# A graph-sum and expert kernel: the histogram of the edge sort as products of two-digit one-hots, the run list filled along with the first loads, and the first chunk ranked ahead of the run addresses

## What was changed

The bin number is split in two digits, `bin >> 3` (13 values) and `bin & 7` (8 values). For eight columns at a time a one-hot of the high digit (13 x 8) and one of the low digit (8 x 8) are made, both with the column as innermost index, and TensorE multiplies one by the other, contracting over the partitions, into a tile of 104 x 64 for each chunk. VectorE keeps the entries where both columns are the same one and adds them up; eight transposes then turn the counts into the former layout. ScalarE makes the bf16 copies of the digits and bins. The zero fill of `runs_out` waits only for its memset, and the first load of `x` comes ahead of the wait for the tables. The one-hot of chunk 0 and its ranking stand ahead of the 28 compares that make the run addresses, on VectorE and on TensorE alike. The functions `start_chunk`, `rank`, `count` and `count_rank` are moved and, but for the count in a wait, unchanged. `P` is 128, `QCOLS` 392, `QOCT` 49, `HIGHS` 13, `CHAINS` 8, `HC` 104, `LC` 64, `QCH` 7.

```diff
+        highs = flat[:, highs_at:highs_at + QOCT * HIGHS * CHAINS].bitcast(BF16)\
+            .rearrange("p (s g h c) -> p s g h c", s=2, g=QOCT, h=HIGHS)
+        lows_at = highs_at + QOCT * HIGHS * CHAINS
+        lows = flat[:, lows_at:lows_at + QOCT * CHAINS * CHAINS].bitcast(BF16)\
+            .rearrange("p (s g l c) -> p s g l c", s=2, g=QOCT, l=CHAINS)
...
-            sp.wait_ge(s_zero, 2)
+            sp.wait_ge(s_zero, 1)
             fill_grid = runs_out.rearrange("(p t) w -> p (t w)", p=P)
             for k in range(FILLS):
                 sp.dma_start(fill_grid[:, k * FILLW:(k + 1) * FILLW], fill).then_inc(s_fill, 16)
 
             sp.dma_start(h_rows[0:1, :], fill[0:1, 0:D]).then_inc(s_fill, 16)
...
-                         empty[:, :, :].rearrange("p t d -> p (t d)")).then_inc(s_zeroed, 16)
...
-            sp.wait_ge(s_tables, 1)
             sp.wait_ge(s_cast, 6)
             load_nodes(0)
+            sp.wait_ge(s_zero, 2)
+            sp.dma_start(expert_in[ZERO_AT:ZERO_AT + EROWS, :].rearrange("(p t) d -> p (t d)", p=P),
+                         empty[:, :, :].rearrange("p t d -> p (t d)")).then_inc(s_zeroed, 16)
+            sp.wait_ge(s_tables, 1)
             node_tiles(0)
...
+            for q in range(QUARTERS):
+                pe.wait_ge(s_quarter, q + 1)
+                for jj in range(QCH):
+                    j = q * QCH + jj
+                    at = j % 8 * LC
+                    for g in range(CHUNK // CHAINS):
+                        o = jj * (CHUNK // CHAINS) + g
+                        last = mm(bank[j // 8][0:HC, at:at + LC], highs[:, q % 2, o].rearrange("p h c -> p (h c)"),
+                                  lows[:, q % 2, o].rearrange("p l c -> p (l c)"),
+                                  start=g == 0, stop=g == CHUNK // CHAINS - 1, skip_group_check=True)
+                last.then_inc(s_hist, 1)
+            pe.wait_ge(s_diag, 2)
+            for l in range(CHAINS):
+                last = nc.tensor.transpose(bank[4 + l // 4][0:CROWS, l % 4 * HC:(l % 4 + 1) * HC], by_digit[:, l, :],
+                                           ident[0:HC, 0:HC])
+            last.then_inc(s_turned, 1)
             pe.wait_ge(s_b1, 16)
             nc.tensor.transpose(bank[7][:, 0:EXPERTS * KH], b1_rows[:, :], ident[0:EXPERTS * KH, 0:EXPERTS * KH])\
                 .then_inc(s_b1T, 1)
-
-
-            for j in range(NCH):
-                pe.wait_ge(s_hot, j + 1)
-                for g in range(GRPS):
-                    last = mm(counts(g % 2), seen[:, P - 1 - j:2 * P - 1 - j], hist_hot[j % 2][:, g],
-                              start=j == 0 and g < 2, stop=j == NCH - 1 and g >= GRPS - 2, skip_group_check=True)
-                last.then_inc(s_hist, 1)
...
+            pe.wait_ge(s_base, 1)
...
+            start_chunk(0)
+            rank(0)
+            rank(1)
+            for g in range(GRPS - 2):
+                count_rank(0, g)
...
-            start_chunk(0)
-            rank(0)
-            rank(1)
-            for g in range(GRPS - 2):
-                count_rank(0, g)
...
+            for q in range(QUARTERS):
+                cols = slice(q * QCOLS, (q + 1) * QCOLS)
+                act.wait_ge(s_bins, 3 * q + 3)
+                for to, of in ((high16, high_i), (low16, low_i), (bins16, tmp_sb)):
+                    a.copy(to[:, cols], of[:, cols]).then_inc(s_digits, 1)
...
-            act.wait_ge(s_tables, 1)
+            act.wait_ge(s_b1T, 1)
+            a.copy(b1T[:, :], bank[7][:, 0:EXPERTS * KH]).then_inc(s_b1c, 1)
             for g in range(GRPS):
                 evac(0, g)
...
             def bins_of(q):
                 cols = slice(q * QCOLS, (q + 1) * QCOLS)
                 dve.wait_ge(s_src[q], 32 if q == QUARTERS - 1 else 16)
-                link(v.tensor_scalar(tmp_sb[:, cols], src_sb[:, cols], 7, None, ALU.arith_shift_right))
-                link(v.tensor_copy(bins16[:, cols], tmp_sb[:, cols]))
-
-            def hist_chunks(a, z):
-                for j in range(a, z):
-                    if j >= 2:
-                        dve.wait_ge(s_hist, j - 1)
-                    one_hot(j, hist_hot[j % 2])
-
-            per = NCH // QUARTERS
-            for q in range(2):
+                v.tensor_scalar(high_i[:, cols], src_sb[:, cols], 10, None, ALU.arith_shift_right).then_inc(s_bins, 1)
+                v.tensor_scalar(low_i[:, cols], src_sb[:, cols], 7, CHAINS - 1, ALU.arith_shift_right,
+                                ALU.bitwise_and).then_inc(s_bins, 1)
+                v.tensor_scalar(tmp_sb[:, cols], src_sb[:, cols], 7, None, ALU.arith_shift_right).then_inc(s_bins, 1)
+
+            def digit_hots(q):
+
+                cols = slice(q * QCOLS, (q + 1) * QCOLS)
+                dve.wait_ge(s_digits, 3 * q + 2)
+                if q >= 2:
+                    dve.wait_ge(s_hist, q - 1)
+                for to, of, n in ((highs, high16, HIGHS), (lows, low16, CHAINS)):
+                    wide = [P, QOCT, n, CHAINS]
+                    last = v.tensor_tensor(to[:, q % 2], numbers8[:, 0:n, :].unsqueeze(1).broadcast_to(wide),
+                                           of[:, cols].rearrange("p (g c) -> p g c", c=CHAINS).unsqueeze(2).broadcast_to(wide),
+                                           ALU.is_equal)
+                last.then_inc(s_quarter, 1)
+
+            dve.wait_ge(s_octs, 3)
+            link(v.tensor_scalar(lane_i, lane_i, CHAINS - 1, None, ALU.bitwise_and))
+            link(v.tensor_copy(chain_no, lane_i))
+            link(v.tensor_scalar(same_chain, chains8, chain_no, None, ALU.is_equal))
+            link(v.memset(by_digit, 0.0))
+            for q in range(QUARTERS):
                 bins_of(q)
-                hist_chunks(q * per, (q + 1) * per)
-
-
-            bins_of(2)
+            digit_hots(0)
+            digit_hots(1)
             dve.wait_ge(s_edge, 64)
             v.tensor_scalar(dst_sb[:, :], dst_sb[:, :], 1, None, ALU.add).then_inc(s_recs, 1)
             dve.wait_ge(s_recs, 1)
-            v.tensor_scalar(tmp_sb[:, :], dst_sb[:, :], 7, None, ALU.arith_shift_right).then_inc(s_recs, 1)
+            v.tensor_scalar(dst_hi[:, :], dst_sb[:, :], 7, None, ALU.arith_shift_right).then_inc(s_recs, 1)
             v.tensor_scalar(dst_sb[:, :], dst_sb[:, :], P - 1, None, ALU.bitwise_and).then_inc(s_recs, 1)
-            hist_chunks(2 * per, 2 * per + 3)
+            digit_hots(2)
+            v.tensor_scalar(src_sb[:, :], src_sb[:, :], P - 1, None, ALU.bitwise_and).then_inc(s_recs, 1)
+            digit_hots(3)
             dve.wait_ge(s_cast, 1)
             v.tensor_tensor(ew_sb[:, :], ew_sb[:, :], pieces[:, 3, :], ALU.subtract).then_inc(s_left, 1)
-            hist_chunks(2 * per + 3, 3 * per)
+
+
+            def own_counts(a, z):
+                for k in range(a // 8, -(-z // 8)):
+                    m = min(8, z - 8 * k)
+                    last = v.tensor_tensor(own_chain[:, 8 * k:8 * k + m],
+                                           bank[k][0:HC, 0:m * LC].rearrange("p (j l c) -> p j l c", j=m, l=CHAINS),
+                                           same_chain[0:HC].rearrange("p (l c) -> p l c", c=CHAINS).unsqueeze(1)
+                                           .broadcast_to([HC, m, CHAINS, CHAINS]), ALU.mult)
+                link(last)
+                link(v.tensor_reduce(by_digit[:, :, a:z].rearrange("p l j -> p j l"), own_chain[:, a:z], AX_X, ALU.add))
+                v.sem_inc(s_diag, 1)
+
+            dve.wait_ge(s_hist, QUARTERS - 1)
+            own_counts(0, 16)
+            dve.wait_ge(s_hist, QUARTERS)
+            own_counts(16, NCH)
             dve.wait_ge(s_cast, 4)
-            bins_of(3)
-            v.tensor_scalar(src_sb[:, :], src_sb[:, :], P - 1, None, ALU.bitwise_and).then_inc(s_recs, 1)
-            hist_chunks(3 * per, 4 * per - 3)
             v.tensor_tensor(ew_sb[:, :], ew_sb[:, :], pieces[:, 4, :], ALU.subtract).then_inc(s_left, 1)
-            hist_chunks(4 * per - 3, 4 * per)
-
-
-            dve.wait_ge(s_hist, NCH)
+            dve.wait_ge(s_numbers, 6)
+            v.tensor_copy(empty[:, :, :].bitcast(F32)[:, :, D], spare[:, :]).then_inc(s_zero, 1)
+
+            dve.wait_ge(s_turned, 1)
             for b in range(2):
-                link(v.tensor_copy(totals[:, GRP * b:GRP * b + GRP, :], counts(b)[0:CROWS].rearrange("p b c -> p c b")))
+                link(v.tensor_copy(totals_all.rearrange("p c (h l) -> p c h l", l=CHAINS)[:, :, :, 4 * b:4 * b + 4],
+                                   bank[4 + b][0:CROWS, 0:4 * HC].rearrange("p (l h c) -> p c h l", l=4, h=HIGHS)))
             link(v.tensor_reduce(cnt[:, 0:BINS], totals[:, :, :].rearrange("p c b -> p b c"), AX_X, ALU.add))
...
+            v.sem_inc(s_base, 1)
+            dve.wait_ge(s_digits, 3 * QUARTERS)
+            chunk_hot(0)
 
 
             dve.wait_ge(s_colsT, 1)
...
-            dve.wait_ge(s_const, 10)
+            dve.wait_ge(s_const, 8)
```

(78 more changed lines are left out.)

## The computation

```python
x = x + _L0_gnn_ref(_layernorm(x), src, dst, edge_weight, weight, b)   # x: 12500 x 256
x = x + _L0_ffn_ref(_layernorm(x)[None], ...)[0]                       # 8 experts, top 2

def _L0_gnn_ref(x, edge_row, edge_col, edge_val, weight, b):
    h = jnp.matmul(x, weight)
    msgs = edge_val[:, None] * h[edge_col]                             # 200000 edges
    return jax.ops.segment_sum(msgs, edge_row, num_segments=12500) + b
```

## Baseline

| | before |
|---|---|
| time, median of three runs | 4369.56 us |
| profiled execution: its own time, its span | 4365.73 us, 4363.9 us |
| DVE busy, span's start to 100 us | 89.7 us |
| DVE busy, 150 to 850 us | 657 us |
| PE granted clock, 0 to 50, 50 to 100, 100 to 150, 150 to 200 us | 1.00, 0.97, 0.61, 0.77 |
| passes over all 1,568 columns that stand between the one-hots | 4 of 0.98 us, 2 of 1.79 us |
| end of the bases (`base16`) | 121.7 us |
| chunk 0: ranking by PE begins; its last copy by ACT ends | 149.0 us; 159.6 us |
| passes over a quarter of the columns (shift; cast) | 4 of 0.36 us; 4 of 0.38 us |

### Profiler output for the unedited kernel

How to read it: one execution, slowest core, us unless ns; L and a number is a source line. 1 busy time by engine, 2 the same in 40 slices (tenths; PEclk the granted TensorE clock), 3 DMA queues, 4 the chain that set the end, 5 groups by cost and what they waited for, 6 DMA issues and landing times. The chain is left out here.

```text
span 4363.9 us, 63437 instructions
## 1 busy us (share of the span) xinstructions
PE 3089.9 (71%) x15672; PEld 1944.4 (45%) x15673; DVE 2840.9 (65%) x6728; ACT 851.9 (20%) x1745; POOL 2864.5 (66%) x2606
## 2 busy tenths in 40 slices
PE   6676677775767767767777777777764438888884
PEld 3444455442333333333333333333324437777773
DVE  8899899993555555555555555555548756566663
ACT  0244344430000000000000000000006634333331
POOL 0177778787777777777777777777736774444442
PEclk9788888886666676666667676766555559999997
DMA  0123111112333333333333333333595334444446
GB/s 26 55 90 100 56 37 37 33 28 61 105 103 106 105 104 105 105 103 105 105 106 106 106 107 107 107 106 107 95 109 194 125 114 75 77 78 78 78 81 155
DMA packets 222959, 401.31 MB, mean 92 GB/s; under 512 B 54167, under 2 KB 155340, under 8 KB 220356
## 3 DMA queue, kind: packets, MB, share of 16 engines
q0 software_dynamic: 137216, 282.92, 27.1%
q1 hardware_dynamic: 78020, 100.02, 7.4%
q10 hardware_dynamic: 7552, 16.78, 1.1%
HBM read 303.88 MB, written 108.73 MB: 95 GB/s over the span
## 5 line engine op out<-in xcount | busy, mean ns | idle before, releaser
L850 PE MATMUL psum<-rows,lohot 128*128 128x256 f32 x3456 | 1601.6, 584 | 607.3 <-DVE lohot L1483 353.1
L641 POOL DMA_INDIRECT rows<-h_rows,fold x1728 | 1657.6, 959 | 551.6 <-issue 468.7
L850 PEld LDWEIGHTS psum<-rows,lohot 128*128 128x128 f32 x3456 | 781.8, 269 | 1405.7 <-DVE lohot L1483 704.7
L1492 DVE TENSOR_TENSOR acc<-acc,psum 128x256 f32 x1728 | 728.2, 421 | 819.8 <-PE psum L850 805.5
L617 POOL DMA_INDIRECT runs_out<-rec_out,addr x448 | 639.3, 1427 | 380.0 <-issue 372.7
L1483 DVE TENSOR_SCALAR lohot<-ramp,fold 128x128 f32<-128x128 f32 x1728 | 617.4, 362 | 169.6 <-issue 162.1
L676 POOL DMA_INDIRECT sums<-rows,node_st x212 | 333.0, 1571 | 396.7 <-DMA sums<-rows,node_st 325.1
L1100 ACT CAST fold<-psum 128x32 int32<-128x32 f32 x54 | 10.1, 186 | 2095.7 <-PE psum L833 2021.9
L894 PE MATMUL psum<-acc,late 128*128 x2544 | 304.2, 282 | 82.7 <-DVE late L1728 82.5
L750 PE MATMUL psum<-lovals,rows 128*128 128x192 bf16 x3136 | 288.5, 247 | 33.5 <-DVE lovals L1412 33.4
L656 POOL DMA_INDIRECT expert_in<-rows,slot_st x196 | 227.2, 1159 | 126.3 <-DVE rows L1616 63.4
(11 more groups left out here) (239 smaller groups left out, 2788.0 us busy)
## 6 DMA issues: line engine op xcount, KB each, us to landing
rows<-h_rows,fold POOLq DMA_INDIRECT x1728, 2.8
late<-expert_in SPq DMA_DIRECT2D x106, 260.0 KB, 3.2
sums<-acc SPq DMA_DIRECT2D x7, 1792.0 KB, 15.8
out_dram<-sums SPq DMA_DIRECT2D x4, 3125.0 KB, 26.2
acc<-in_x_dram SPq DMA_DIRECT2D x13, 896.0 KB
h_rows<-late SPq DMA_DIRECT2D x42, 256.0 KB
acc<-in_L_ffn_W_dram ACTq DMA_DIRECT2D x16, 512.0 KB, 8.7
weight_pairs<-acc ACTq DMA_DIRECT2D x8, 1024.0 KB, 5.2
```

What stands on the lines that cost most here:

```text
L641: pool.indirect_dma_start(out=rows[:, slot_k, :], out_offset=None, in_=h_rows[:, :], in_offset=bass.IndirectOffsetOnAxis(ap=rec_idx[:, b, ...
L850: mm(bank[k % 4][:, 0:D], pick[:, k % 4, :], rows[:, k % PER, :], start=True, stop=True).then_inc(s_sum, 1)
L1492: v.tensor_tensor(at, at, bank[k % 4][:, 0:D], ALU.add).then_inc(s_acc, 1)
```

## On the chip

Run time went down by 1.3%.

| | before | after |
|---|---|---|
| median of the timed runs | 4368.88 us (4 runs, 4367.06 to 4370.42) | 4310.23 us (4 runs, 4309.47 to 4311.34) |
| ratio after / before | | 0.9866, 95% interval 0.9849 to 0.9883 |
| profiled execution: its own time, its span | 4365.73 us, 4363.9 us | 4311.34 us, 4309.6 us |

The kernel is 58.7 us faster by the medians and 54.3 us by the two spans: the profiled run of the kernel before was 3.2 us under its median, that of the kernel after 1.1 us above its own.

A forecast was written before the change was run, and what follows sets the result against it. The prediction took VectorE to bound the kernel where the change acts. Savings of 63 us (histogram) and 2.5 us (ranking of chunk 0) gave 4369.6 - 65.5 = 4304 us, with 4292 to 4320 holding it 8 times in 10.

The forecast's parts named there:

- eight one-hots: Histogram on VectorE: 4.5 us for a quarter's one-hots, 18.1 us for all four quarters, instead of about 84.
- The size of the histogram's gain: Histogram at the kernel's start: the copy of the counts begins near 43 us instead of 106.44, saving 63 us.
- the end of the wait for the last load of `src`: Histogram: VectorE waits for the left-over column, issued at 3.63 us and landing 7.7 us later, so until 11.3 us.
- masking and adding up: Histogram, after the one-hots: about 5 us, an estimate by size.
- TensorE's products hide: Histogram on TensorE: 196 narrow products, some 45 ns each, stay hidden.
- The ranking is moved, not hidden: Ranking of chunk 0: 40 us instead of 42.5 from bases to first use of ranks, saving 2.5, mostly the wait for x.
- All later stages hang on the first chunk, so the start's gain moves the end: From the first chunk to the kernel's end: the start's whole gain arrives, 4369.6 - 65.5 = 4304 us.
- the strongest way to end slower: Sum stage: 1,728 row gathers costing 40 ns more each would lose 69 us, giving 4373 us; chance of slower 0.01.

## Looking back

### Why the prediction came out as it did

**The main cause.** The kernel became 58.7 us faster (4368.88 to 4310.23 us) because VectorE makes the histogram's one-hots out of two digits: eight one-hots of 17.95 us together stand where 28 had taken some 84 us, and the counts are ready 64.0 us earlier. With the histogram alone changed, and everything else put back, the kernel took 4315.1 us against 4366.95 before, 51.9 us less. With everything but the histogram changed it took 4363.9 us, a ratio of 0.9992 (0.9982 to 1.0002) that can't be told from no change.

**The size of the histogram's gain: right.** It was forecast that the counts would be copied near 43 us instead of 106.44, 63 us earlier; they were copied at 42.47 us, 64.0 us earlier. The terms held one by one: eight one-hots 17.95 us (18.1 forecast), the end of the wait for the last load of `src`, its left-over column, at 11.7 us (11.3), masking and adding up 4.9 us with a wait of 0.39 in it (5). The estimate rested on one-hots going at the old rate per element. The trace agrees: 32,928 elements per partition in 17.95 us are 0.545 ns each, and 5,488 in 3.02 us are 0.550. The Trainium skill, "VectorE: DVE Perf Modes", section "The perf-mode tier table (the rule you actually need)", has `tensor_tensor` on bf16 in SBUF at its 2x tier; both old and new one-hots are of that kind, so the gain had to come from fewer elements, and did.

**TensorE's products hide: right, with a wrong price.** 45 ns each had been taken from the address products, of two columns, which go at the pace of VectorE's compares (28 in 20 us, 16 products after each). The digit products, 49 in 4.46 us, took 91 ns each, at a granted clock of 1.00 (2.4 GHz) against 0.50 to 0.56 (1.2 GHz for most of it) in the address stage. Nearly all of it is covered by the loading of new weights for each: 49 loads were busy for 4.32 of the 4.46 us, 88 ns a load of 104 columns, where 16 loads of 128 columns for the address products took 0.51 us, 32 ns each. They still hid, but by little: the products of a quarter of the columns took 4.46 us, its one-hots 4.51, and of the last quarter VectorE waited 0.39 us for them.

**The ranking is moved, not hidden: right.** 40 us had been forecast from the end of the bases (`base16`) to VectorE's first use of the ranks of chunk 0, where it had been 42.5; it took 38.6. Of the 1.4 us between, nearly all is the two compares that run beside the ranking: the sum had them in its 20 us of compares, and the other 26 took 18.59 us. VectorE idled for 8.46 us behind the ranking that now stands ahead of the address products. With the ranking alone put back behind them, the kernel took 4309.0 us, no slower than the changed kernel's 4310.2, and its third pass over the ranks even started 2.4 us earlier, because the statistics of x then run beside the ranking. What gained in this stretch is the early load of x and the early fill: with these also put back, the wait for x returned (10.6 us) and the time went from 4309.0 to 4315.1 us. The two were put back together, so their shares aren't known.

**"All later stages hang on the first chunk, so the start's gain moves the end": this step failed in part.** The gain at the first use of the ranks was 67.6 us, 2 more than forecast, and 54.3 us of it were left at the end of the profiled execution. 2.1 us went in the loop over the chunks, 9.8 us in the sum stage, some 1.3 us in all that follows. (All this is the profiled pair. By the medians the gain at the end is 58.7 us, and where the other runs lost less isn't shown.) The sum stage is paced by 1,728 row gathers that GpSimd issues one after the other; the median of one went from 946 to 953 ns. The prediction had named these gathers as the strongest way to end slower, with 40 ns, and saw nothing that would do it; 6 or 7 ns came. The time came out only 6 us over the forecast of 4304, although 13.3 us were lost, since the start had gained 2 us more than forecast and the medians lie 4.3 us closer to it than the profiled pair: that part is luck.

**What makes the gathers slower is narrowed down, not settled.** It is not when the stage runs, nor the new histogram: the kernel before, with one short instruction more (an iota of one column) at the head of GpSimd's program, had gathers of 953 ns and took 4381.1 us against 4367.7 (ratio 1.0029, 1.0019 to 1.0040). It is not the numbers of the semaphores: with the seven new ones declared last, the gathers kept 953 ns. Nor is it the number of instructions alone: with one taken from the changed kernel's GpSimd program, so that it had as many as before, they kept 953 ns. Every kernel with 953 ns had a one-column int32 iota at the head of that program, and both with 946 ns had none. Whether it is that instruction, or how the rest of the program lies behind it, wasn't tried.

### What to carry to other kernels

A one-hot over many bins costs its engine one element for each bin; if TensorE sums it anyway, two digits whose one-hots are multiplied cost only the sum of their ranges (8 x 13 + 8 x 8 = 168 elements for eight columns instead of 784). TensorE didn't pay for it here: its products fell from 72.9 to 17.7 us, as they became fewer and narrower (392 of 392 columns, then 196 of 64). The price was above all masking and adding up on VectorE, 4.9 us, and eight transposes, 1.6 us on TensorE. Moving a serial step ahead of another on the same engine won nothing here, as hardly anything ran beside it: look first for what its neighbours wait for, here a load stuck behind a wait it didn't need. When a change touches the program of an engine that paces a long stage by thousands of small instructions, compare that instruction's median to the nanosecond; 7 ns took back 10 us of 68.

### What the runs showed of the hardware

An instruction of GpSimd that issues a gather can change its duration by 0.7% (946 to 953 ns, the higher value in six of the eight kernels, the lower in two, and nothing between) through an edit at the head of the program, some 1,000 us earlier, that has nothing to do with it. The 448 scatters of the loop over the chunks went the other way in the same kernels: their shortest took 971 ns and their median 1,192 in the two, 966 and 1,183 to 1,188 in the six.

A shift on VectorE didn't end until GpSimd's iota had. In the kernel after, a shift of 392 int32 columns, 0.35 to 0.37 us elsewhere, took 2.07 us beside the iota, and that iota took 2.03 us instead of 1.87 before. All five kernels with the new histogram show the 2.07 and the 2.03 us. The timeline of the kernel after, 4 to 7 us, first VectorE's:

```profile
4.81 2.07 DVE L1285 TENSOR_SCALAR acc<-acc 128x392 int32<-128x392 int32 x1
6.80 0.40 DVE L1286 TENSOR_SCALAR acc<-acc 128x392 int32<-128x392 int32 x1
```

and GpSimd's:

```profile
4.63 2.03 POOL L632 IOTA rows<- 128x2048 f16 x1
6.62 0.31 POOL L634 IOTA run_no<- 128x16 f32 x1
```

The shift ends 0.2 us after the iota does. In the kernel before a one-hot ran beside the same iota and took 3.02 us, as it does elsewhere. The timeline of the kernel before, 4 to 8 us, first VectorE's, then GpSimd's:

```profile
4.21 3.02 DVE L1227 TENSOR_TENSOR hot<-numbers,bins 128x5488 bf16<-128x5488 bf16 x1
```

```profile
4.38 1.87 POOL L599 IOTA rows<- 128x2048 f16 x1
```

The Trainium skill, "GPSIMD Engine Reference", section "Specifications", has GpSimd's SBUF interfaces shared with VectorE, with contention where VectorE's instruction is in a 2-port mode or has two SBUF inputs. The shift's rows agree with contention, though no run here shows its mode; the one-hot has two SBUF inputs and wasn't slowed, so for it, beside an iota, the measurement decides. The delay cost nothing here, since VectorE then waited 3.42 us for a load.
